# One layer of gated linear attention and quantised LoRA feed-forward: row and column groups, the order of scans and maxima, and LayerNorm columns

## What was changed

Five things are changed.

- LoRA: the factors are held twice, in partitions 0 to 47 and 64 to 111. The matmuls for the first PSUM bank use the lower copy, those for the second bank the upper one, and they alternate. A single `lora` call makes both banks, and the merge waits for both.
- The gates' first factor: the eight products of a tile, 16 columns wide, become 32 columns wide (padded with zeros) and go to four column groups, two products in each. The second factor stands four times in the 128 partitions, so that its product adds the four groups. The bias moves from a row of ones into the activation.
- The scans: in a step with Q and K, each of the two scans comes right behind K's output of its half, and the maxima come behind them.
- The maxima: at most one in more of the steps, none in a step with Q and K, and they go on into steps that also quantise.
- LayerNorm 1: its small columns are kept apart by the tile's parity. The wait on GpSimd's update of the tile before becomes one on the tile two before, and GpSimd makes the factors of tile 1 between its updates of tile 0.

```diff
 # pieces by step
-            for _ in range(2):
...
+            for _ in range(2 if g < free[0] else 1):
+                if copies and g >= done[copies[0][0]]:
+                    put(g, *copies.pop(0))
+        elif g < free[0]:
+            n_max = 1 if g < 17 or g - 1 in QK_AT or g % 8 == 3 else 2
+        else:
+            n_max = 0 if g - 1 in QK_AT else 1
-        for _ in range(1 if g in QK_AT or g - 1 in QK_AT else 2):
+        for _ in range(0 if g in QK_AT else n_max):
 # SyncE
+            for r in range(1, 4):
+                e.dma_start(out=wgk2[32 * r:32 * r + 16, :], in_=wgk2[0:16, :]).then_inc(s["wg2c"], 16)
...
+                if g == STEP_OF[("bf", 3)] + 1:
+                    e.wait_ge(s["ac_pc"], N_PC - 1)
+                    e.dma_start(out=lor[64:80, 1024:5120], in_=lor[0:16, 1024:5120]).then_inc(s["lorb"], 16)
 # GpSimd
-            ln1(0)
-            ln1(1)
+            for j in range(4):
+                rstd1(j)
+            for j in range(4):
+                x1(j)
+                rstd1(4 + j)
+            for j in range(4):
+                x1(4 + j)
 # TensorE
-                    mm = e.matmul(out=R[2][0:16, :], lhsT=wgk1[:, k * 16:(k + 1) * 16],
-                                  rhs=xT[t % 2][:, k * 512:(k + 1) * 512], start=(k == 0), stop=(k == 7))
-                mm.then_inc(s["pe_t1"], 1)
+                    r = 32 * (k % 4)
+                    mm = e.matmul(out=R[2][r:r + 32, :], lhsT=wgk1[:, k * 32:(k + 1) * 32],
+                                  rhs=xT[t % 2][:, k * 512:(k + 1) * 512], start=(k < 4), stop=(k >= 4))
+                    if k >= 4:
+                        mm.then_inc(s["pe_t1"], 1)
...
-                e.matmul(out=R[2 + oo][:], lhsT=wgk2[0:17, o * 128:(o + 1) * 128], rhs=t1a[0:17, :],
+                e.matmul(out=R[2 + oo][:], lhsT=wgk2[:, o * 128:(o + 1) * 128], rhs=t1a,
...
-                    for k in range(4 * hf, 4 * hf + 4):
-                        mm = e.matmul(out=R[2 + hf][:, (k % 4) * 128:(k % 4 + 1) * 128],
-                                      lhsT=lor[0:16, k * 128:(k + 1) * 128],
-                                      rhs=lor[0:16, 1024 + n * 128:1024 + (n + 1) * 128],
-                                      start=True, stop=True)
+                    for k in range(4):
+                        for hf in range(2):
+                            r = 64 * hf
+                            mm = e.matmul(out=R[2 + hf][:, k * 128:(k + 1) * 128],
+                                          lhsT=lor[r:r + 16, (4 * hf + k) * 128:(4 * hf + k + 1) * 128],
+                                          rhs=lor[r:r + 16, 1024 + n * 128:1024 + (n + 1) * 128],
+                                          start=True, stop=True)
+                            if k == 3:
+                                mm.then_inc(s["pe_lo"], 1)
...
+                    for hf in range(2):
+                        r = 32 + 64 * hf
+                        e.matmul(out=R[2 + hf][:], lhsT=lor[r:r + 16, (k + hf) * 128:(k + hf + 1) * 128],
+                                 rhs=lor[r:r + 16, 4096 + dh * 512:4096 + (dh + 1) * 512],
+                                 start=True, stop=True).then_inc(s["pe_lo"], 1)
 # VectorE
-                e.wait_ge(s["pe_lo"], 2 * n + hf + 1)
+                e.wait_ge(s["pe_lo"], 2 * n + 2)
...
+                if g in QK_AT:
+                    for oo in range(2):
+                        k_out(QK_AT[g], oo)
+                        if g in GK_AT:
+                            scan(GK_AT[g], oo)
                 for p in PIECES[g]:
...
-                if g in QK_AT:
-                    k_out(QK_AT[g])
-                    if g in GK_AT:
-                        scan(GK_AT[g])
...
-                    if t >= 1:
-                        e.wait_ge(s["gp_x1"], 4 * (t - 1) + j + 1)
-                    norm(n, xj, 15 * j, "ve_bn", "ve_ag")
+                    if t >= 2:
+                        e.wait_ge(s["gp_x1"], 4 * (t - 2) + j + 1)
+                    norm(n, xj, 60 * (t % 2) + 15 * j, "ve_bn", "ve_ag")
```

More of the change, by code:

```diff
@@ L29 @@
 C_BFC = 156
-N_COLS = 188
+C_NB = 188
+N_COLS = 196
 SEMS = """
-const one kfcl mskl wg1 wg2 lorl xta0 xta1 xt0 xt1 wqk0 wqk1 wqk2 wqk3 wv0 wv1 wv2 wv3 wg_0 wg_1 wg_2 wg_3
+const nbl kfcl mskl wg1 wg2 wg2c lorl lorb xta0 xta1 xt0 xt1 wqk0 wqk1 wqk2 wqk3 wv0 wv1 wv2 wv3 wg_0 wg_1 wg_2 wg_3
 ql0 ql1 ql2 qs0 qs1 so0 so1 so2 so3 sc_dma wo_l bpj_l wpl
@@ L38 @@
 pe_t1 pe_gk pe_v pe_g pe_sc pe_kt pe_o pe_kv pe_qk pe_lo pe_wo pe_fc pe_pp pe_pj
[L39 removed]
+ve_z ve_nb ve_t1 ve_b ve_scm ve_kt ve_st ve_og ve_q ve_am ve_scl ve_mg ve_ms
 ve_wo ve_bn ve_ag ve_xb ve_pj ve_b2 ve_a2 ve_y
@@ L85, in piece_plan @@
     copies = [("wo", n) for n in range(16)] + [("bf", n) for n in range(4)] + [("bp", 0)]
-    ready = {}
-    for g in range(10, free[0]):
+    done = {"wo": 0, "bf": NS, "bp": NS}
+    for g in range(10, NS):
+        if g in free:
+            put(g, "qf" if free.index(g) < 32 else "qp", free.index(g) % 32)
         if g in QK_AT:
-            for _ in range(2):
[L90 to L93, removed]
-        for _ in range(1 if g in QK_AT or g - 1 in QK_AT else 2):
+            for _ in range(2 if g < free[0] else 1):
[6 more added lines that the diff above has]
+        for _ in range(0 if g in QK_AT else n_max):
             if maxima:
@@ L98, in piece_plan @@
                 if n == 31:
-                    ready["bf" if kind == "af" else "bp"] = g + 3
+                    done["bf" if kind == "af" else "bp"] = g + 3
     assert not maxima and not copies, (maxima, copies)
-    for n, g in enumerate(free):
-        put(g, "qf" if n < 32 else "qp", n % 32)
+    assert [g for g in free if steps[g] and any(kinds[p] == ("qp", 0) for p in steps[g])][0] > done["bp"] + 4
     return kinds, steps
@@ L157, in build_program @@
     kb = nc.dram_tensor("kb", [128, 768], BF16, kind="ExternalInput").ap()
-    kone = nc.dram_tensor("kone", [1, 512], BF16, kind="ExternalInput").ap()
     yout = nc.dram_tensor("y", [NTOK, D], F32, kind="ExternalOutput").ap()
@@ L179, in build_program @@
         mskT = S_("mskT", [128, 128])
-        wgk1 = S_("wgk1", [128, 128])
+        wgk1 = S_("wgk1", [128, 256])
         cols = S_("cols", [128, N_COLS], F32)
         row = S_("row", [128, 128], F32)
-        lnc = S_("lnc", [128, 120], F32)
+        lnc = S_("lnc", [128, 180], F32)
         def col(i, n=1):
@@ L240, in _ @@
         def _(e):
-            e.dma_start(out=t1a[16:17, :], in_=kone[:, :]).then_inc(s["one"], 16)
+            e.dma_start(out=col(C_NB, 8), in_=w["bgk2"][:, :]).then_inc(s["nbl"], 16)
             e.dma_start(out=col(C_NLN16, 3), in_=w["kfc"][:, :]).then_inc(s["kfcl"], 16)
@@ L316, in _ @@
                                     allow_slow_non_contiguous=True).then_inc(s["sc_dma"], 16)
+                if g == STEP_OF[("bf", 3)] + 1:
+                    e.wait_ge(s["ac_pc"], N_PC - 1)
+                    e.dma_start(out=lor[64:80, 1024:5120], in_=lor[0:16, 1024:5120]).then_inc(s["lorb"], 16)
+                if g == STEP_OF[("bp", 0)] + 1:
+                    e.wait_ge(s["ac_pc"], N_PC)
+                    e.dma_start(out=lor[96:112, 4096:5120], in_=lor[32:48, 4096:5120]).then_inc(s["lorb"], 16)
                 if 1 <= g <= NS:
@@ L402, in _ @@
             e.dma_start(out=wgk1[:], in_=w["Wgk1"][:, :]).then_inc(s["wg1"], 16)
+            e.wait_ge(s["ve_z"], 1)
+            e.dma_start(out=wgk2[0:16, :], in_=w["Wgk2"][:, :]).then_inc(s["wg2"], 16)
             for i in range(2):
@@ L416, in _ @@
                             in_=w["Wg"][:, h * 4096:(h + 1) * 4096]).then_inc(s["wg_%d" % h], 16)
-            e.dma_start(out=lor[0:16, 0:1024], in_=w["Afc"][:, :]).then_inc(s["lorl"], 16)
-            e.dma_start(out=lor[32:48, 0:4096], in_=w["Apj"][:, :]).then_inc(s["lorl"], 16)
+            for r in range(0, 128, 64):
+                e.dma_start(out=lor[r:r + 16, 0:1024], in_=w["Afc"][:, :]).then_inc(s["lorl"], 16)
+                e.dma_start(out=lor[r + 32:r + 48, 0:4096], in_=w["Apj"][:, :]).then_inc(s["lorl"], 16)
             def state_k(g):
@@ L462, in rstd @@
                                 op=ALU.pow).then_inc(s[done], 1)
[L464 to L478, removed]
@@ L480, in _, with x1 @@
-            ln1(0)
-            ln1(1)
+            def x1(n):
+                t, j = n // 4, n % 4
+                c0 = 60 * (t % 2) + 15 * j
+                xj = xr[t % 2][:, j * 1024:(j + 1) * 1024]
+                e.wait_ge(s["ve_xb"], n + 1)
+                e.wait_ge(s["gp_rs"], n + 1)
+                e.tensor_scalar(out=xj, in0=xj, scalar1=lnc[:, c0 + 12:c0 + 13], op0=ALU.subtract,
+                                scalar2=lnc[:, c0 + 14:c0 + 15], op1=ALU.mult).then_inc(s["gp_xn"], 1)
+                if n == 0:
+                    e.wait_ge(s["bpj_l"], 16)
+                e.wait_ge(s["gp_xn"], n + 1)
+                e.tensor_tensor(out=xj, in0=xj, in1=bpj, op=ALU.add).then_inc(s["gp_x1"], 1)
@@ L482, in _, with rstd1 @@
```

(91 more changed lines are left out.)

17 lines of the change are left out of this document (7 added, 10 removed).

## The program it belongs to

```python
# attention: 4 heads, keys of 256, values of 512 a head; x: [16, 2048, 1024]
gk = log_sigmoid(x @ Wgk1 @ Wgk2 + bgk2) / 16     # Wgk1: [1024, 16], Wgk2: [16, 1024]
b = cumsum(gk)                                     # within a chunk
q_g, k_intra, k_state = q * exp(b) * scale, k * exp(-b), k * exp(b_last - b)
o = (tril(q_g @ k_intra.T)) @ v + q_g @ S          # S: the state, chunk after chunk
S = S * exp(b_last) + k_state.T @ v
x = layernorm(x + (rms_norm(o) * g_norm_w * silu(x @ Wg)) @ Wo)          # LayerNorm 1
# feed-forward: W_fc [4096, 1024], W_proj [1024, 4096], LoRA of rank 16
Wq = clip(round(W / s), -128, 127) * s,  s = max(|W|) / 127              # one s for a matrix
lin(x, W, b, A, B) = x @ Wq.T + b + 2 * (x @ A.T) @ B.T
x = layernorm(x + lin(gelu(lin(x, W_fc, b_fc, A_fc, B_fc)), W_proj, b_proj, A_proj, B_proj))
```

## Where the time went without the edit

| | before |
|---|---|
| time, median of 3 runs | 2114.2 us |
| profiled execution, its own time | 2109.86 us |
| profiled execution, span of the slowest core | 2108.3 us |
| TensorE (PE) busy | 2034.3 us, 96% |
| VectorE (DVE) busy | 878.0 us, 42% |
| ScalarE (ACT) busy | 757.9 us, 36% |
| GpSimd (POOL) busy | 538.8 us, 26% |
| share of the chain that ended last | PE 81%, ACT 5%, issue 5%, DMA 4%, DVE 3%, POOL 2% |

### Its profile

One profiled execution on the slowest core, in us unless ns is written; L12 is line 12 of the kernel. 1 busy time (PEld: TensorE's weight loads), 2 busy tenths in 40 slices (PEclk: granted clock), 3 DMA queues, 4 the chain that ended last, 5 costly groups with the idle time before them and its releaser, 6 DMA issues.

```text
span 2108.3 us, 32042 instructions; the slowest of 8 cores (2098.9 to 2108.3 us)
## 1 busy us (share of the span) xinstructions
PE 2034.3 (96%) x9776; PEld 909.1 (43%) x9776; DVE 878.0 (42%) x1433; ACT 757.9 (36%) x1238; POOL 538.8 (26%) x738
## 2 busy tenths in 40 slices
PE   6989989999999999999799999999999999999998
PEld 2434434444444444443344444444444444444443
DVE  2567667766666666665300122122210321122202
ACT  3556645556665666642040401303104022030030
POOL 3322222323222222231640041050130500502300
PEclk9999999999999999999899999999999999999999
DMA  9947554532434443379706528156064280551631
GB/s 152 181 150 193 178 171 133 152 100 93 122 120 123 141 126 120 122 199 249 227 1 170 130 59 200 41 130 170 18 173 110 78 204 20 149 150 32 170 115 65
DMA packets 186341, 276.04 MB, mean 131 GB/s; under 512 B 111297, under 2 KB 127810, under 8 KB 182706
## 3 DMA queue, kind: packets, MB, share of 16 engines
q1 hardware_dynamic: 182306, 252.77, 41.9%
q0 software_dynamic: 3872, 21.20, 6.2%
HBM read 215.44 MB, written 54.53 MB: 128 GB/s over the span
## 4 chain that ended last, share of the span: by engine, by line
PE 81%; ACT 5%; issue 5%; DMA 4%; DVE 3%; POOL 2%; SPq 1%; DVEq 0%; ACTq 0%; POOLq 0%
PE r L723 21%; PE r L668 10%; PE r L512 9%; PE r L564 7%; PE r L589 7%; PE o L691 7%; PE r L691 7%; PE pt L691 3%; PE psc L691 3%; PE r L638 2%; DMA mem<-WfcT 2%; ACT mem L755 1%; PE o L617 1%; ACT L782 1%; ACT mem L782 1%
## 5 line engine op out<-in xcount | busy, mean ns | idle before, releaser
L824 ACT ACTIVATE mem<-r,cols 128x512 bf16<-128x512 f32 x256 | 198.8, 777 | 798.4 <-PE r L723 798.4
L723 PE MATMUL r<-mem,wts 128*128 128x512 bf16 x2048 | 443.5, 379 | 0.6 <-ACT mem L824 0.6
L723 PEld LDWEIGHTS r<-mem,wts 128*128 128x128 bf16 x2048 | 200.3, 98 | 242.5 <-issue 1.0
L564 PE MATMUL r<-wts,mem 128*128 128x512 bf16 x1024 | 244.1, 381 | 10.8 <-DVE mem L859 10.8
L589 PE MATMUL r<-wts,mem 128*128 128x512 bf16 x1024 | 245.0, 382 | 8.3 <-ACT mem L782 8.3
L458 POOL TENSOR_SCALAR lnc<-lnc 128x1 f32<-128x1 f32 x64 | 32.3, 504 | 845.2 <-DVE lnc L971 747.0
L512 PE MATMUL r<-mem,wts 128*128 128x512 bf16 x1024 | 233.3, 381 | 5.2 <-DVE mem L850 3.2
L668 PE MATMUL r<-wts,mem 128*128 128x512 bf16 x1024 | 224.7, 382 | 11.3 <-DVE mem L990 11.3
L990 DVE TENSOR_TENSOR mem<-r,mem 128x512 f32<-128x512 f32 x64 | 44.1, 691 | 375.0 <-PE r L668 375.0
L691 PE MATMUL r<-mem 128*128 128x512 bf16 x640 | 190.8, 379 | 0.8 <-DVE mem L1008 0.8
L691 PE MATMUL o<-mem 128*128 128x512 bf16 x640 | 190.6, 379 | 0.6 <-DVE mem L1008 0.6
(11 more groups left out here) (92 smaller groups left out, 2218.3 us busy)
## 6 DMA issues: line engine op xcount, KB each, us to landing
mem<-wpj_s SPq DMA_DIRECT2D x120, 512.0 KB, 3.8
mem<-WfcT SPq DMA_DIRECT2D x64, 512.0 KB, 4.4
mem<-WpjT SPq DMA_DIRECT2D x64, 512.0 KB, 4.5
og_s<-mem SPq DMA_DIRECT2D x128, 128.0 KB, 3.4
mem<-xin SPq DMA_DIRECT2D x32, 512.0 KB, 5.8
y<-mem SPq DMA_DIRECT2D x31, 512.0 KB, 5.1
mem<-Wo SPq DMA_DIRECT2D x16, 512.0 KB, 5.3
wfc_s<-mem SPq DMA_DIRECT2D x32, 256.0 KB, 2.6
```

The costliest lines, as they stand in the source:

```text
L564: mm = e.matmul(out=R[0][:], lhsT=x0[:, k * 512 + c * 128:k * 512 + (c + 1) * 128], rhs=wv[:, h * 4096 + k * 512:h * 4096 + (k + 1) * 512] ...
L723: mm = e.matmul(out=R[o % 2][:], lhsT=wfc[:, o * 1024 + k * 128:o * 1024 + (k + 1) * 128], rhs=x1T[:, k * 512:(k + 1) * 512], start=(k == ...
L824: e.activation(out=h1[:, o * 512:(o + 1) * 512], in_=R[o % 2][:], func=AF.Gelu, scale=col(C_SF), bias=col(C_BFC + o)).then_inc(s["ac_h"], 1)
```

## Timing with the edit

Run time went down by 1.0%.

| | before | after |
|---|---|---|
| time, median of 13 runs each, on the same chips | 2115.45 us | 2092.06 us |
| ratio to before, with its 95% interval | | 0.9899 [0.9881, 0.9917] |
| profiled execution, span of the slowest core | 2108.3 us | 2089.1 us |
| spans of all eight cores, mean | 2103.1 us | 2082.7 us |

The kernel is 1.0% faster, 21 us, of 38 us forecast.

A forecast was written before the change was run, and what follows sets the result against it. The prediction took TensorE to set the end, busy for 96% of the span. Early waits 13, out projection 10, LoRA 7 and low-rank product 8 sum to 38 us, off 2114 us: 2076 us, between 2052 and 2100 us.

The forecast's parts named there:

- The early waits: TensorE's waits for VectorE (10.8 us) and ScalarE (8.3 us) at K's and the gating products: about 13 us freed.
- The low-rank product: Gates' first factor: four column groups turn eight matmul starts into two, some 1.2 us a tile, 8 us over seven tiles.
- LoRA on two row groups: LoRA factors: two row groups at once take 0.2 us from each of 64 steps; 7 of 13 us counted.
- the eight weight loads: In the first LoRA factor's steps: eight weight loads are left, one reason to count only 7 of 13 us.
- stores hold some merges: Merges behind the LoRA matmuls: some are held by stores, another reason to count only 7 of 13 us.
- The out projection's wait: TensorE's single 11.3 us wait, hanging on GpSimd's four residual updates: nearly all of it goes, 10 us.
- The maxima in steps with merges: Maxima left over come into steps with merges: costs little while VectorE has slack; no size given.
- The forecast way to slower: Narrow matmuls run one after the other across groups: 1.72 us a step, 2138 us; slower by over 2% had chance 0.03.

## Review

### Why the prediction was right in its direction and range, and where it missed

The main cause of the gain is what was forecast: TensorE sets the end, and the change took waits and matmul time off it in the steps before the quantising ones. From step 10 to 61 the kernel went from 388.2 to 369.8 us, 18.4 of the 20.4 us by which the cores' mean span fell. The main cause of the miss is that the maxima moved behind step 61: with the old plan of pieces put back alone, steps 61 to 95 took 248.4 us in place of 261.1. That is 12.7 us, against 9.0 us that the new plan brought before step 61.

- **The early waits, forecast at 13 us: right in size, 13.2, but partly by luck.** The size is the 18.4 us less four low-rank products at 1.29 us. The forecast counted on 13 of the 19 us of two waits of TensorE, for VectorE to empty K's bank and for ScalarE. (The product that waits for K's bank is V's next one, not K's own, as the forecast has it.) Together these two fell from 19.1 to 9.5 us on the slowest core, which is 9.6 us. With the old plan of maxima put back alone, 4.2 of the 13.2 us stayed and 9.0 went. Of these 9.0 us, 5.3 are the place of the first scale's computation, which the forecast did not count: before, VectorE waited 7.05 us there for one small DMA, and in the changed kernel its longest such wait was 3.9 us. That was read from the traces step by step and not run by itself. So 3.7 us are left to fewer maxima, and 4.2 to the order of scans and K's outputs together with the extra activation that takes ScalarE's table load ahead of the gates'; these two were not run apart.
- **The low-rank product, forecast at 8 us: right, 9.0.** Eight matmuls in four column groups hold TensorE for 0.54 us in place of 1.83, on seven tiles.
- **LoRA on two row groups, forecast at 7 us: right in size, if the plan is left out.** TensorE's own time fell by 14 us, more than the 13 counted, as the eight weight loads did not hold the first factor (0.33 us in place of 0.55). With the old plan put back, 4.8 us of it arrive in steps 61 to 95 (255.8 - 248.4, less two low-rank products) and 3.3 from step 95 to 127 (225.2 - 220.6, less one low-rank product), 8.1 together, by subtraction. In the changed kernel, putting all LoRA matmuls back on one row group cost 5.2 us there. The rest turns into a wait: the state's update waits for the merges 12.5 us with the old plan put back and 21.4 us with the new one, in place of 5.5. The forecast said that stores hold some merges, and they do: on the slowest core VectorE's merges waited for stores 9.9 us before and 16.6 us after. The Trainium skill says of this, on the page TensorEngine Tiling (Array Packing) under PSUM Bottleneck, that tiling makes TensorE faster but not the emptying of PSUM; this case agrees, with 0.22 us saved in each of 64 steps on TensorE, 14 us, and 5 to 8 us of them at the end.
- **The out projection's wait, forecast at 10 us: wrong, 4.0 in all that follows the last step.** The step that failed is "with columns by parity and the new order nearly all of it goes". GpSimd did let go, but VectorE's same instruction then waited 11.0 us for tile 0's transposes, which read the buffer that it writes, and TensorE 8.3 us behind it in place of 11.3. In the traces the transposes stand in the queue behind eight weight loads of 1 MB, and the first landed 1.0 us after the last load; the later tiles' four took 7.5 to 10.8 us in all. With a buffer of its own for tile 1's copy, this stretch fell by 6.5 us more.
- **The maxima in steps with merges, said to cost little "while VectorE has slack": wrong, 12.7 us.** This is the step that cost the most. VectorE had slack on average, but the pieces for the maxima share three buffers with the pieces that are quantised, and a load into a maximum's buffer goes out only behind that maximum: the pieces to be quantised went out 6.8 us ahead of their scaling in place of 18.6. With the late maxima shortened to 64 columns alone nothing was gained (262.3 us in steps 61 to 95, against 261.1); with their pieces left unloaded 5.9 us came back, and with both gone 9.4. Of the other 3.3 us, 2.4 lie where the second scale's computation ends and where the LoRA factor's copy is waited for; the rest stays open.

The sum, with these sizes: 13.2 + 9.0 + 8.1 + 4.0 - 12.7 = 21.6 us, less 0.6 us at the start, is 21.0 us, against 20.4 measured (several of the sizes are themselves differences between the same stretches, so the sum is no separate proof). The forecast way to slower, narrow matmuls that run one after the other, did not come: they overlap, as their starts show.

### What to carry to other kernels

An engine's average slack does not tell what work moved onto it will cost: ask what the work brings along, here a load into a shared set of buffers whose order it sets. When a wait on one engine is taken away, look in the waiting engine's own order for what it needs next, which here came almost as late as the first, and look in the DMA queue for what stands ahead of it. And count a faster matmul stage as a gain only up to the emptying of its banks.

### What the runs showed of the hardware that was not expected

- Eight matmuls of 128 columns in two row groups, each with its own weight load, took 0.33 us in place of 0.55: the weight loads overlapped as well, the eight of them busy for 0.23 us in place of 0.44.
- Eight matmuls of 512 columns in four column groups took 0.54 us in place of 1.83, 3.4 times as fast, with 128 rows in use in each.
- Four DMA transposes within SBUF, issued behind eight loads of 1 MB on the same queue, landed only behind them: the first 26 us after its issue began and 1.0 us after the last load. The later tiles' four took 7.5 to 10.8 us.
